# Second attention: a second set of scores by key instead of turned weights

### What does this kernel compute?

```python
q, k, v = (h @ Wq + bq) , (h @ Wk + bk), (h @ Wv + bv)   # h: normed tokens, per image 256 x 32
scores = q @ k.T / sqrt(32)                              # 256 x 256 per image
att = softmax(scores, axis=-1)
x = x + att @ v
x = x + moe(layernorm(x))                                # router, top two of the experts
```

### Which lines change?

The weights are no longer turned. The scores are computed a second time with keys on partitions (`scores_by_key`, two halves s of 128 keys, 256 queries each), into the PSUM bank that held the first ones. The negated maxima, one per query and on partitions, are brought into a row by a product with the identity (`minus_rows`), copied to SBUF by ScalarE (`copy_minus`), and added to the scores in PSUM by a product of one row of ones with that row (`less_maxima`). ScalarE's exp then reads 512 columns at once, without bias and without sums. The sums of the weights come from products with a tile of ones in `values3`, on the two column tiles that its products with the values leave free; they are turned along with the weighted values, and VectorE takes the reciprocals for each half behind its turn. The filler ahead of the first turn (`keep_clock(4, 2)`) is gone, that ahead of the last turn of sums has 3 products instead of 2. `idle` is a 128 x 128 tile of ones. The diff, cut to its core:

```diff
@@ -271,10 +271,9 @@
         bias_q3 = sb("bias_q3", [P, 1])
         k3 = sb("k3", [P, N])
         val3 = sb("val3", [P, NB * BQ, C])
-        den3 = sb("den3", [P, NB * BQ])
+        minus3 = sb("minus3", [P, B2, T])
         nm3 = sb("nm3", [P, B, TH])
         pr3 = sb("pr3", [P, B, TH, T])
-        prT = sb("prT", [P, 4, TH, T])
 
         gate = sb("gate", [P, NB * BQ, E])
         gate2 = sb("gate2", [P, NB * BQ, E])
@@ -353,8 +352,9 @@
         nA_ps, nA_ready, q3_ps, k3_ps, v3_ps, q3_ready, k3_ready, val3_ready = (
             sem("nA_ps"), sem("nA_ready"), sem("q3_ps"), sem("k3_ps"), sem("v3_ps"), sem("q3_ready"),
             sem("k3_ready"), sem("val3_ready"))
-        s3_ps, nm3_ready, pr3_ready, prT_ps, prT_a, prT_v, pv3_ps = (
-            sem("s3_ps"), sem("nm3_ready"), sem("pr3_ready"), sem("prT_ps"), sem("prT_a"), sem("prT_v"), sem("pv3_ps"))
+        s3_ps, nm3_ready, minus_ps, minus_ready, turned3_ps, pr3_ready, pv3_ps = (
+            sem("s3_ps"), sem("nm3_ready"), sem("minus_ps"), sem("minus_ready"), sem("turned3_ps"), sem("pr3_ready"),
+            sem("pv3_ps"))
         router_ps, gate_logit, gate_exp, expert_ps, expert_read, moe_ps, moe_ready = (
             sem("router_ps"), sem("gate_logit"), sem("gate_exp"), sem("expert_ps"), sem("expert_read"), sem("moe_ps"),
             sem("moe_ready"))
@@ -423,9 +423,8 @@
         Q2_BANK, K2_BANK, V2_BANK = (6, 4), (7, 3), 2
         SCORE2_BANK = (6, 7, 1, 0, 2, 3, 4, 6)
         NUM2_BANK, DEN2_BANK, TURN2_BANK = (5, 1), (7, 0), (5, 7)
-        NUM3_BANK, TURN3_BANK = (3, 0), (4, 5)
-        MIXER_BANK, NA_BANK, Q3_BANK, K3_BANK, V3_BANK = (4, 5), (6, 1), (2, 0), (3, 1), 3
-        COPIED_BY_ACT = (0, 2, 4)
+        SCORE3_BANK, WEIGH3_BANK, TURN3_BANK, MINUS_BANK = (4, 5, 6, 7, 1, 2, 4, 5), (3, 6), (2, 1), 0
+        MIXER_BANK, NA_BANK, Q3_BANK, K3_BANK, V3_BANK = (4, 5), (6, 1), (2, 2), (3, 1), 3
         FIRST_TAPS = SEGS[0] // 16
         TAP_ROWS = (slice(FIRST_TAPS, sum(SEGS) // 16), slice(0, FIRST_TAPS))
 
@@ -1002,29 +1001,21 @@
 
             keys(0)
 
-            def copy_prT(j):
-                if j not in COPIED_BY_ACT:
-                    dve.wait_ge(prT_ps, j + 1)
-                    if j >= 4:
-                        dve.wait_ge(pv3_ps, (j - 4) // 2 + 1)
-                    V.tensor_copy(prT[:, j % 4].rearrange("s k t -> s (k t)"), PS[:, 1 + j % 2, :]).then_inc(prT_v, 1)
-
-            for b in range(B):
-                dve.wait_ge(s3_ps, b + 1)
-                V.tensor_reduce(nm3[:, b, :], PS[:, 4 + b % 4, :].rearrange("t (h s) -> t h s", h=TH), AX.X, ALU.max,
+            for j in range(B):
+                dve.wait_ge(s3_ps, j + 1)
+                V.tensor_reduce(nm3[:, j, :], PS[:, SCORE3_BANK[j], :].rearrange("t (h s) -> t h s", h=TH), AX.X, ALU.max,
                                 negate=True).then_inc(nm3_ready, 1)
-                if b == 1:
+                if j == 1:
                     keys(1)
-                if b == 2:
+                if j == 3:
                     values()
-                if b >= 2:
-                    copy_prT(b - 2)
-            copy_prT(B - 2)
-            copy_prT(B - 1)
-            dve.wait_ge(pr3_ready, TH * B)
-            step(V.reciprocal(rden2[:], den3[:]))
             for b2 in range(B2):
                 dve.wait_ge(turn_ps, B2 + b2 + 1)
+                turned = PS[:, TURN3_BANK[b2], :].rearrange("t (i h a q c) -> t i h a q c", i=2, h=TH, a=2, c=C)
+                inverse = rden2[:, halves2[b2]].rearrange("t (h a q) -> t h a q", h=TH, a=2)
+                for a in range(2):
+                    last = V.reciprocal(inverse[:, :, a], turned[:, 1, :, 1 - a, :, 0])
+                step(last)
                 weigh(halves2[b2], PS[:, TURN3_BANK[b2], 0:T].rearrange("t (n c) -> t n c", c=C))
                 token_var(halves2[b2])
             for b2 in range(B2):
@@ -1274,27 +1265,29 @@
                 if b2 == 0:
                     A.activation(unread[:], bn_std[:], ACT.Exp)
 
-            def copy_prT(j):
-                if j in COPIED_BY_ACT:
-                    act.wait_ge(prT_ps, j + 1)
-                    if j >= 4:
-                        act.wait_ge(pv3_ps, (j - 4) // 2 + 1)
-                    A.activation(prT[:, j % 4].rearrange("s k t -> s (k t)"), PS[:, 1 + j % 2, :], ACT.Copy).then_inc(prT_a, 1)
+            def copy_minus(i):
+
+                rows_, b2 = slice(i % 2 * 2 * C, (i % 2 + 1) * 2 * C), i // 2
+                act.wait_ge(minus_ps, i + 1)
+                A.activation(minus3[rows_, b2, :], PS[rows_, MINUS_BANK, 0:T], ACT.Copy).then_inc(minus_ready, 1)
+
+            def weights(j):
+                act.wait_ge(turned3_ps, j // 2 + 1)
+                A.activation(pr3[:, j].rearrange("s k t -> s (k t)"), PS[:, SCORE3_BANK[j], :], ACT.Exp).then_inc(pr3_ready, 1)
 
             def copy_sums(b2):
                 act.wait_ge(pv3_ps, 2 * (b2 + 1))
-                A.activation(sums[:, 0, b2 * T:(b2 + 1) * T], PS[:, NUM3_BANK[b2], 0:T], ACT.Copy).then_inc(sums_read, 1)
-
-            for j in range(B):
-                bq, b2, _ = by_row_tile(j)
-                act.wait_ge(nm3_ready, j + 1)
-                for h in range(TH):
-                    n = (b2 * TH + h) * BQ + bq
-                    A.activation(pr3[:, j, h, :], PS[:, 4 + j % 4, h * T:(h + 1) * T], ACT.Exp, bias=nm3[:, j, h:h + 1],
-                                 accum_out=den3[:, n:n + 1]).then_inc(pr3_ready, 1)
-                if j >= 2:
-                    copy_prT(j - 2)
-            copy_sums(0)
+                A.activation(sums[:, :, b2 * T:(b2 + 1) * T], PS[:, WEIGH3_BANK[b2], :].rearrange("c (i t) -> c i t", i=2),
+                             ACT.Copy).then_inc(sums_read, 1)
+
+            copy_minus(0)
+            for i in range(B // 2):
+                weights(2 * i)
+                if i < B // 2 - 1:
+                    copy_minus(i + 1)
+                weights(2 * i + 1)
+                if i == 2:
+                    copy_sums(0)
             copy_sums(1)
 
             for b2 in range(B2):
@@ -1689,51 +1682,69 @@
             queries_keys(0)
             keep_clock(1)
 
+            def place3(j):
+                bq, b2, _ = by_row_tile(j)
+                return bq, b2, slice(bq * C, (bq + 1) * C), b2 * T
+
             def scores3(js):
 
                 for h in range(TH):
                     for j in js:
-                        bq, b2, _ = by_row_tile(j)
-                        rows_, o = slice(bq * C, (bq + 1) * C), b2 * T
-                        if j >= 4:
-                            pe.wait_ge(pr3_ready, TH * (j - 3))
-                        last = M.matmul(PS[:, 4 + bq, h * T:(h + 1) * T], q3[rows_, o + h * P:o + (h + 1) * P],
+                        _, _, rows_, o = place3(j)
+                        last = M.matmul(PS[:, SCORE3_BANK[j], h * T:(h + 1) * T], q3[rows_, o + h * P:o + (h + 1) * P],
                                         k3[rows_, o:o + T], start=True, stop=True)
                         if h == TH - 1:
                             last.then_inc(s3_ps, 1)
 
-            def wait_copied(j):
-                if j in COPIED_BY_ACT:
-                    pe.wait_ge(prT_a, sum(i in COPIED_BY_ACT for i in range(j + 1)))
-                else:
-                    pe.wait_ge(prT_v, sum(i not in COPIED_BY_ACT for i in range(j + 1)))
-
-            def turn3(j):
-                pe.wait_ge(pr3_ready, TH * (j + 1))
-                if j >= 2:
-                    wait_copied(j - 2)
+            def minus_rows(i):
+
+                pe.wait_ge(nm3_ready, 2 * (i + 1))
+                if i >= 2:
+                    pe.wait_ge(minus_ready, i - 1)
+                for h in range(TH):
+                    for j in (2 * i, 2 * i + 1):
+                        _, _, rows_, _ = place3(j)
+                        last = M.matmul(PS[rows_, MINUS_BANK, h * P:(h + 1) * P], nm3[:, j, h:h + 1].broadcast_to([P, C]),
+                                        e_("ident"), start=True, stop=True)
+                last.then_inc(minus_ps, 1)
+
+            def scores_by_key(i):
+
                 for s in range(TH):
-                    for h in range(TH):
-                        o = (s * TH + h) * P
-                        last = M.transpose(PS[:, 1 + j % 2, o:o + P], pr3[:, j, h, s * P:(s + 1) * P], e_("ident"))
-                last.then_inc(prT_ps, 1)
+                    for j in (2 * i, 2 * i + 1):
+                        _, _, rows_, o = place3(j)
+                        M.matmul(PS[:, SCORE3_BANK[j], s * T:(s + 1) * T], k3[rows_, o + s * P:o + (s + 1) * P],
+                                 q3[rows_, o:o + T], start=(s == 0), stop=False)
+
+            def less_maxima(i):
+                pe.wait_ge(minus_ready, i + 1)
+                for s in range(TH):
+                    for j in (2 * i, 2 * i + 1):
+                        _, b2, rows_, _ = place3(j)
+                        row = slice(rows_.start, rows_.start + 1)
```

(51 more changed lines are left out.)

### What did one profiled run look like?

How to read it: one execution, slowest core, us unless ns; L and a number is a source line. 1 busy time by engine, 2 the same in 40 slices (tenths; PEclk the granted TensorE clock), 3 DMA queues, 4 the chain that set the end, 5 groups by cost and what they waited for, 6 DMA issues and landing times.

```text
span 292.7 us, 5644 instructions
## 1 busy us (share of the span) xinstructions
PE 269.1 (92%) x2089; PEld 172.9 (59%) x2089; DVE 211.4 (72%) x404; ACT 168.1 (57%) x341; POOL 118.3 (40%) x115
## 2 busy tenths in 40 slices
PE   8997959999889989899999988899999999999996
PEld 7684623333333334333423457677999999757896
DVE  3959579999998999899997443677495144568790
ACT  8471588979897889788883131376212040783401
POOL 5000349799996899799865100005500000000000
PEclk9999599999999999999999999999999997999999
DMA  6722152722205200440000746940000000000001
GB/s 207 192 38 32 33 91 35 237 41 40 44 14 110 42 0 2 81 83 1 0 2 2 227 174 127 149 69 2 2 2 0 2 0 3 1 0 2 0 2 36
DMA packets 42333, 15.56 MB, mean 53 GB/s; under 512 B 39289, under 2 KB 40578, under 8 KB 42050
## 3 DMA queue, kind: packets, MB, share of 16 engines
q1 hardware_dynamic: 42306, 15.20, 24.2%
HBM read 8.24 MB, written 2.49 MB: 37 GB/s over the span
## 4 chain that ended last, share of the span: by engine, by line
PE 44%; DVE 16%; POOL 11%; ACT 10%; DMA 7%; issue 6%; SPq 4%; ACTq 0%; DVEq 0%
PE PS L1668 9%; PE PS L1412 7%; PE PS L1318 7%; POOL prod L548 6%; DVE prod L773 5%; DMA taps_dram<-taps_half 5%; SPq L515 4%; PE PS L1428 4%; ACT hat_x L1133 3%; PE PS L1798 2%; DVE mhat L764 2%; ACT upper L1121 2%; PE PS L1640 1%; DMA taps<-taps_dram 1%; PE PS L1630 1%
## 5 line engine op out<-in xcount | busy, mean ns | idle before, releaser
L773 DVE TENSOR_TENSOR prod<-PS,hat_x 128x1024 f32<-128x1024 f32 x72 | 87.2, 1213 | 4.0 <-PE PS L1412 3.9
L548 POOL TENSOR_TENSOR prod<-prod 128x512 f32<-128x512 f32 x62 | 78.6, 1278 | 19.1 <-DVE prod L773 18.9
L1412 PE MATMUL PS<-mhat,img 64*128 64x512 f32 (+1 forms) x320 | 79.8, 582 | 4.1 <-DVE prod L773 4.1
L1127 ACT ACTIVATE abs_x<-PS 128x512 f32<-128x512 f32 x72 | 43.1, 598 | 19.6 <-PE PS L1399 16.9
L1412 PEld LDWEIGHTS PS<-mhat,img 64*128 64x128 f32 x320 | 27.0, 187 | 21.7 <-issue 15.3
L1318 PE MATMUL PS<-idle 128*128 128x128 f32 x248 | 37.5, 306 | 1.0 <-POOL idle L526 1.0
L1133 ACT ACTIVATE hat_x<-abs_x 128x1024 f32<-128x1024 f32 x36 | 38.3, 1063 | 0.0
L1318 PEld LDWEIGHTS PS<-idle 128*128 128x128 f32 x248 | 34.9, 218 | 3.6 <-issue 2.3
L764 DVE SCALAR_TENSOR_TENSOR mhat<-PS,upper 128x256 f32<-128x256 f32 x72 | 30.2, 419 | 8.3 <-ACT upper L1121 7.6
L1398 PEld LDWEIGHTS PS<-rows,above 48*128 48x128 bf16 x72 | 6.8, 94 | 39.9 <-issue 39.6
L1428 PE MATMUL PS<-prod,deform 128*32 128x256 f32 x328 | 25.4, 389 | 3.2 <-POOL prod L548 2.3
(11 more groups left out here) (311 smaller groups left out, 449.8 us busy)
## 6 DMA issues: line engine op xcount, KB each, us to landing
taps<-taps_dram SPq DMA_DIRECT2D x16, 120.0 KB, 3.9
cblock<-cblock_dram SPq DMA_DIRECT2D x1, 1585.5 KB, 6.8
mix<-mix_dram SPq DMA_DIRECT2D x1, 1462.0 KB, 6.9
taps_dram<-taps_half SPq DMA_DIRECT2D x4, 256.0 KB, 3.5
taps_dram<-taps_half SPq DMA_DIRECT2D x4, 224.0 KB, 2.4
deform<-deform_dram SPq DMA_DIRECT2D x1, 788.5 KB, 6.0
matrices<-m_plus_dram SPq DMA_DIRECT2D x4, 128.0 KB, 3.4
matrices<-m_minus_dram SPq DMA_DIRECT2D x4, 128.0 KB, 3.6
```

The lines of the kernel that those rows point to most:

```text
L548: nc.gpsimd.tensor_tensor(prod[:, q % NPROD, k, :, 0], prod[:, q % NPROD, k, :, 0], prod[:, q % NPROD, k, :, 1], ALU.add).then_inc(both_re ...
L773: V.tensor_tensor(prod[:, q % NPROD, k].rearrange("p h s t -> p h (s t)"), PS[:, S1 + 2 * k:S1 + 2 * k + 2, :], hat_x[:, q % NBUF], ALU.mu ...
L1127: A.activation(abs_x[:, h], PS[:, X_REP, :], ACT.Abs).then_inc(abs_x_ready, 1)
L1412: last = M.matmul(PS[:, S1 + 2 * k + h, c0:c1], img[half, b, k, :], mhat[half, q % NBUF, c0:c1], start=True, stop=True)
```

### How fast was the old version?

| | before |
|---|---|
| median time of 2 runs | 294.32 us |
| the profiled execution: its time / its span | 294.43 us / 292.7 us |
| TensorE (PE) busy | 269.1 us, 92% |
| VectorE (DVE) busy | 211.4 us, 72% |
| ScalarE (ACT) busy | 168.1 us, 57% |
| GpSimd (POOL) busy | 118.3 us, 40% |
| mean granted TensorE clock | 0.982 of full speed |
| window 254 to 258 us: PE / DVE / ACT busy | 4.00 / 3.34 / 3.73 us |
| window 258 to 262 us: PE / DVE / ACT busy | 4.00 / 2.76 / 3.19 us |
| window 262 to 266 us: PE / DVE / ACT busy | 2.95 / 1.93 / 1.74 us |
| granted clock in these three windows | 1.00 |

### What did the forecast say?

TensorE's own work was taken to set the second attention's stage: 10.0 us added, 5.4 removed, net +4.6; less perhaps 0.8 for batches following their like and the reciprocals' saving, about +3.6 us. Forecast 297.9 us, range 295.8 to 300.3.

### Faster or slower?

The kernel now needs 1.9% more time.

The changed kernel took 299.64 us, the median of 11 runs, against 294.01 us of the kernel before (10 runs beside them): 1.0189 times as long, 95% interval 1.0131 to 1.0247. A second comparison, of four more executions with seven of the kernel before, gave 1.0179 (1.0148 to 1.0210). Four of these 16 executions of the changed kernel (the profiled one counted) took 304.2 to 309.6 us at a mean granted clock of 0.945 to 0.966; both ratios leave these out. The profiled execution took 298.91 us.

The account below looks back on a forecast made before the run.

Parts of the forecast that it names:

- The sum: Second attention, up to VectorE's start on the result: net +4.6 us on TensorE, about +3.6 us after the savings.
- the reciprocals: VectorE ahead of 265.82 us: one reciprocal and the last copy of turned weights, about 0.7 us, become two small reciprocals, 0.45.
- What is added: TensorE, second attention: four batches each of scores by key, ones row (about 1.0 us each) and rows of maxima (0.5), 10.0 us.
- What is removed: TensorE, second attention: 8 turns at 1.09 us a pair, 4.4 us, and 1.06 us of filler go, 5.4 us together.
- What follows itself more closely: TensorE, second attention: batches of the same tile shape that follow each other should save perhaps 0.8 us.
- The sums of the weights on idle column tiles: TensorE's value batches: the sums ride along on idle column tiles, so these batches stay at 1.06 us.
- The strongest way to no loss: TensorE's 13 batches on row tiles overlap to 0.75 us each, giving back 3 us: 294.8 us; within 2% had 0.85.
- The worse case: TensorE's one-row products don't run side by side: 4 us more, 302 us; slower by over 2% had 0.13.

### Why was the prediction right?

The prediction said slower by about 3.6 us, 297.9 us, because TensorE sets the stage and is given more than is taken off. The kernel took 299.64 us, inside the range of 295.8 to 300.3, and was slower beyond its interval. The main cause is the one named: TensorE's own products. With the maxima left out of the second scores, and all else of the change in place, the kernel took 290.33 us, a ratio of 0.9926 (0.9879 to 0.9973) to the kernel before. So the way of the maxima back into the scores costs 6.4 us of TensorE's time (the stage's length in the traces and the time at equal clock agree), which is more than the 4.3 us of loss; the second set of scores and the sums on idle column tiles, in place of the turns, gain some 2.1 us of the stage. The sum was 0.8 to 0.9 us too small all the same, in two of its terms above all: the work taken off and the reciprocals.

Point by point:

- What is added. Predicted 10.0 us: four batches each of rows of maxima at 0.5, scores by key at 1.0 and one-row products at 1.0. Measured from start to next start: 2.22, 3.96 and 3.85, together 10.03. A batch of 256 columns whose inner dimension is one row took 0.86 to 1.07 us, one of 32 rows 0.87 to 1.06 us. The Trainium skill says the like of a product of 32 rows against one of 128 (TensorE: Matmul & The Clock Gate, Why this matters for your kernels): alone it takes the same time, and the gain is in running tiles together. The trace agrees for one row against 32.
- What is removed. Predicted 5.4 us, mis-sized: the turns at 1.09 a pair and the filler at 1.06 were busy times, whose tails overlap the next group. From start to next start the eight turns (L1718) had 4.10 us and the filler 0.89, together 4.99. This term was too large, by 0.4 us; the prediction itself had the turns at 0.5 each where it added up the stage. The rows of the kernel before, from the first turn on:

```profile
254.97 1.04 PE L1718 MATMUL PS<-early,pr 128*128 128x128 f32 x8
...
257.00 0.66 PE L1718 MATMUL PS<-early,pr 128*128 128x128 f32 x4
257.58 1.06 PE L1728 MATMUL PS<-prT,val 128*32 128x256 f32 x8
258.57 0.66 PE L1718 MATMUL PS<-early,pr 128*128 128x128 f32 x4
259.16 1.13 PE L1700 MATMUL PS<-k,q 32*128 32x256 f32 x8
...
261.24 1.06 PE L1728 MATMUL PS<-prT,val 128*32 128x256 f32 x8
262.70 0.63 PE L1718 MATMUL PS<-early,pr 128*128 128x128 f32 x4 [0.40 <-ACT prT L1282]
263.25 1.06 PE L1728 MATMUL PS<-prT,val 128*32 128x256 f32 x8
264.24 0.66 PE L1718 MATMUL PS<-early,pr 128*128 128x128 f32 x4
```

- What follows itself more closely. Predicted 0.8 us, measured 0.85: 0.29 on the two batches of first scores (1.06 each before, 0.87 and 0.96 after) and 0.56 on the value batches, of which 0.40 was a wait of a turn for ScalarE's copy behind one of them before. That wait isn't what the prediction had in mind, so the agreement of the number is in part luck. In the changed kernel a batch on row tiles (32 rows or one row) takes 0.86 or 0.87 us to the next start with row tiles on both sides, 0.96 or 0.97 with other shapes on one side, 1.06 or 1.07 with other shapes on both. The Trainium skill says that a change of the tiling mode drains TensorE (TensorEngine Tiling (Array Packing), Key Properties); the trace agrees, at about 0.1 us a change.
- The sums of the weights on idle column tiles are free, as predicted: value batches of 16 records start the next product after 0.88 to 1.00 us, those of 8 records before after 0.98 or 0.99.
- The reciprocals. Predicted to gain about 0.25 us, because a late copy of turned weights also leaves. From the first turn to VectorE's start it was 1.19 us before and 0.98 after, a gain of 0.21. But the second pair of reciprocals stands between the halves of a VectorE that is busy all along, and moves the end by 0.28 us; the prediction counted two small reciprocals where there are four, two for each half.
- The sum. 10.03 - 4.99 - 0.85 = +4.2 us to the first turn of sums, -0.2 for the hand-over, +0.3 for the second pair, +0.2 because the stage begins that much later: +4.5 us at the end of both halves, and 4.4 on the span. Behind them the two kernels take the same, 21.02 and 21.01 us from VectorE's last reciprocal to the end of the span. The prediction had +3.6.
- The rest, from the 4.4 us between the profiled spans to the 5.5 us between the means that the ratio compares (298.99 and 293.45), goes with the clock. At the same mean granted clock (0.987 or 0.988) the changed kernel took 296.95 us and the kernel before 292.6, 4.35 more; but the changed kernel was never granted more than 0.988, and 11 of the 26 executions of the kernel before that ran beside the experiments had 0.992 to 0.994, at 290.75 to 293.17 us. Why is not shown. The ratio's interval spans 3.9 to 7.3 us and doesn't separate the two. The forecast of 297.9 us started from 294.32, a median of two executions, and so lies between the 296.95 at equal clock and the measured median; that is luck too.
- The strongest way to no loss was put as batches on row tiles that overlap. In the changed order they don't, since batches that follow each other use the same two row tiles. Where they used different ones they could: with the maxima left out of the second scores 16 records of two batches ran within 1.2 us, and with all three kinds of batch done for four images at a time the kernel took 294.22 us, 1.0053 (1.0003 to 1.0103) times the kernel before.
- The worse case, one-row products that don't run side by side, did not come: eight records on two row tiles took 0.86 to 1.07 us, and with four images at a time 16 on four row tiles took 0.98.

The rival, that TensorE waits for the maxima's round trip over VectorE and ScalarE, was tested by letting the one-row products read a row of the queries that lies ready, with all copies still done. The stage kept its length, 14.75 us to the first turn of sums against 14.74. TensorE's wait for VectorE's maxima stayed in that run; in the changed kernel it shows once, with 0.3 us.

### What carries over to other kernels?

Cost a new product on a busy TensorE by its streamed columns and by the distance from start to next start, never by its flops: here a batch of one-row products took as long as one of 32-row products (0.86 to 1.07 us and 0.87 to 1.06 us), and a batch on two row tiles as long as one on four (0.97 us both), so that the idle tiles doubled its price. Before turned data are replaced by a second product, count every helper product that comes with it; here the second scores with the sums on idle tiles gained 2.1 us and the helpers took 6.4. An instruction set between two halves of a busy VectorE counts on the path: the second pair of reciprocals moved the end by 0.28 us.

### What did the runs show of the hardware that was not expected?

The granted clock fell to its lower level while TensorE showed no idle time. With a row of ones added in place of the row of maxima and the wait for ScalarE's copy left out it stood at 1.00 at 254 to 256 us and at 0.50 from 258 to 276, with TensorE busy throughout; ahead of the fall, from 251.71 us on, only products of 32 columns, 32 rows or one row ran. All four executions took 304.6 to 306.5 us. The changed kernel runs batches of the same shapes, and in its trace the clock stayed at 1.00 from 254 to 280 us, so these shapes alone don't settle it. With the rows of maxima, the second scores and the one-row products done for four images at a time it stood at 0.51 at 257 to 258 us and at 0.50 at 258 to 260, behind a gap of 1.21 us. The changed kernel took 304.2 to 309.6 us at a mean clock of 0.945 to 0.966 in four of 16 executions; in 27 executions of the kernel before the mean clock was never under 0.975. That these four lost it in the new stage is argued from this, not shown, as no trace of one was taken.

Products on different row tiles started in another order than that of the program. With the maxima left out of the second scores, products of the second set on two row tiles started at 252.97, 253.29 and 253.50 us, while first scores that stand ahead of all of them in the program, on the other two row tiles, started at 253.12, 253.33 and 253.55.
